# Second attention: operands turned directly behind the product of Y, first scores of a batch ahead of the last values of the batch before

### What does this kernel compute?

```python
y = ln(attn1(x) @ Wout, g_out)                  # first attention: 16 heads of 64, one shared key/value head,
                                                # a null key, causal mask, position bias
h = rms(y, n1_w)
q, k, v = rms(heads(h @ wq.T), qn_w), rms(heads(h @ wk.T), kn_w), heads(h @ wv.T)   # second attention: 16 heads of 8
p = softmax(causal(q @ k.T * 8 ** -0.5))
y2 = y + zero_first_32_columns((p @ v) @ wo.T)
out = x + y2 + zero_first_32_columns(moe(rms(y2, n2_w)))    # top 2 of 4 experts
```

### What was edited?

For batches 1 and 2, TensorE turns the operands directly behind the product of Y of the next batch instead of between the two groups of values (batch 1) or ahead of the output product of batch 0 (batch 2). The first scores of batches 1 and 2 stand ahead of the last values of the batch before instead of behind them. VectorE does the head sums and head norms of batch 1 ahead of the statistics of Y of batch 2, and writes the operands of batches 1 and 2 directly behind the statistics of the next Y. ScalarE evacuates the outputs of batches 0 and 1 behind the first two exponentials of the next batch. ScalarE also squares queries and keys from their copy in SBUF instead of from PSUM, so the PSUM pair is given back after the copy; the squares have a semaphore of their own. The order for batch 3 and the operations themselves are unchanged.

```diff
--- before.py
+++ after.py
@@ -271,7 +271,7 @@
             kx_ready root_ln root_exp root_steps q_proj qsq_ready qss_raw qss_ready qinv_ready qn_ready q_turned qt_ready
             qk_chunk qk_x exp_done px_exp px_ready mult_done late_added pv_done z_done o_evac
             zmax_done zinv_ready zinv_stored zinv_spread on_ready y_done y_parts y_stat y_var y_rstd y_norm x2_done
-            r_stat r_var r_rstd h2_ready h2_turned hT2_ready qkv_done raw_ready ln_done s64_ready r64_ready qkn_ready
+            r_stat r_var r_rstd h2_ready sq2_ready h2_turned hT2_ready qkv_done raw_ready ln_done s64_ready r64_ready qkn_ready
             v2_zeroed v2_cleared sq_x_ready s64_raw newton
             masks_ready ops_turned pair_act pair_dve qk2_chunk pv2_done o2_evac o2_turned rz2_ready ao_turned
             aoT_ready wo_done x3_done
@@ -611,10 +611,11 @@
                 if b > 1:
 
                     act.wait_ge(s["qkn_ready"], b - 1)
-                nc_.copy(qk_raw[:, b % 2], group[:, :, 0:2 * D])
+                nc_.copy(qk_raw[:, b % 2], group[:, :, 0:2 * D]).then_inc(s["pair_act"], 1)
                 if b:
                     act.wait_ge(s["s64_ready"], b)
-                nc_.activation(sq2, group[:, :, 0:2 * D], ACT.Square).then_inc(s["pair_act"], 1)
+                act.wait_ge(s["pair_act"], PAIR["p", b][2])
+                nc_.activation(sq2, qk_raw[:, b % 2], ACT.Square).then_inc(s["sq2_ready"], 1)
 
             def head_roots(b):
 
@@ -690,6 +691,8 @@
             for b in range(B):
                 chunk2(b, 0, 0)
                 chunk2(b, 0, 1)
+                if 0 < b < B - 1:
+                    evacuate2(b - 1)
                 if b < B - 1:
                     qkv_read(b + 1)
                 chunk2(b, 1, 0)
@@ -702,7 +705,8 @@
                 chunk2(b, 2, 1)
                 if b == 1:
                     turned(0)
-                evacuate2(b)
+                if b >= B - 2:
+                    evacuate2(b)
 
 
             def unit(b, n, out, func=ACT.Gelu, scale=1.0, width=512):
@@ -928,7 +932,7 @@
                 v.tensor_scalar(hT2[:], mb[:, 0:S], cols[:, C_N1:C_N1 + 1], D ** 0.5, ALU.mult, ALU.mult).then_inc(s["hT2_ready"], 1)
 
             def head_sums(b):
-                dve.wait_ge(s["pair_act"], PAIR["p", b][2])
+                dve.wait_ge(s["sq2_ready"], b + 1)
                 v.tensor_reduce(s64[:], sq2.rearrange("p t (h d) -> p t h d", d=HD), AX.X, ALU.add).then_inc(s["s64_raw"], 1)
                 dve.wait_ge(s["s64_raw"], b + 1)
                 v.tensor_scalar(v64[:], s64[:], 1.0 / HD, EPS, ALU.mult, ALU.add).then_inc(s["s64_ready"], 1)
@@ -1158,12 +1162,12 @@
                     v.scalar_tensor_tensor(dst, product_bank(n), wts[:, T * b + t, i:i + 1], dst, ALU.mult, ALU.add).then_inc(s["res_part"], 1)
                     dve.wait_ge(s["res_part"], T * E * b + n + 1)
 
-            stats_y(2)
             head_sums(1)
             head_norms(1)
+            stats_y(2)
+            operands_out(1)
             scaled_y(2)
             x2_sums(2)
-            operands_out(1)
             x2_scaled(2)
 
             x2_gain(2)
@@ -1171,10 +1175,10 @@
             head_sums(2)
             head_norms(2)
             stats_y(3)
+            operands_out(2)
             scaled_y(3)
             x2_sums(3)
             x2_scaled(3)
-            operands_out(2)
             add_attention(0)
 
             x2_gain(3)
@@ -1575,25 +1579,25 @@
             pe.wait_ge(s["hT2_ready"], 2)
             pe.wait_ge(s["y_norm"], 2)
             out_product(2)
+            turn_operands(1)
             round2(0, 2)
             values2(0, 0)
-            turn_operands(1)
+            round2(1, 0)
             values2(0, 1)
 
-            round2(1, 0)
             turn_x2(2)
             turn_outputs(0)
             project2(2)
             round2(1, 1)
             out_product(3)
+            turn_operands(2)
             round2(1, 2)
             values2(1, 0)
             turn_back(0)
-            turn_operands(2)
+            round2(2, 0)
             out_product2(0)
             values2(1, 1)
 
-            round2(2, 0)
             turn_x2(3)
             turn_outputs(1)
             project2(3)
```

### What did one profiled run look like?

How to read it: one execution, slowest core, us unless ns; L and a number is a source line. 1 busy time by engine, 2 the same in 40 slices (tenths; PEclk the granted TensorE clock), 3 DMA queues, 4 the chain that set the end, 5 groups by cost and what they waited for, 6 DMA issues and landing times.

```text
span 231.9 us, 4540 instructions
## 1 busy us (share of the span) xinstructions
PE 211.6 (91%) x1814; PEld 143.8 (62%) x1814; DVE 144.1 (62%) x310; ACT 118.3 (51%) x169; POOL 72.6 (31%) x137
## 2 busy tenths in 40 slices
PE   7879987979999999999998789978979999999995
PEld 6644354535345448445766557755666898999884
DVE  2889998628295597699780673553834464356424
ACT  2276777984672861465136447448465624224240
POOL 7564146503000680691182173200405040040000
PEclk9999999999999999999999999999999999999999
DMA  6920570000006107100704400000000000000000
GB/s 213 404 92 3 120 253 3 1 0 3 0 4 158 24 5 164 21 0 17 170 0 88 100 3 0 3 0 3 3 1 3 0 3 23 0 0 27 23 0 23
DMA packets 5920, 11.33 MB, mean 49 GB/s; under 512 B 792, under 2 KB 4988, under 8 KB 5132
## 3 DMA queue, kind: packets, MB, share of 16 engines
q1 hardware_dynamic: 5900, 11.06, 17.1%
HBM read 10.42 MB, written 0.63 MB: 48 GB/s over the span
## 4 chain that ended last, share of the span: by engine, by line
PE 66%; DVE 16%; ACT 9%; issue 4%; DMA 2%; POOL 2%; SPq 0%; ACTq 0%; DVEq 0%
PE banks L1625 14%; PE banks L1366 10%; PE banks L1334 7%; PE banks L1399 6%; PE banks L1484 5%; PE banks L1389 4%; ACT probs L634 4%; ACT probs L678 3%; PE banks L1663 3%; PE banks L1677 3%; PE banks L1488 2%; DVE qss L792 2%; PE banks L1274 2%; DMA rows<-in_rows 2%; PE banks L1429 2%
## 5 line engine op out<-in xcount | busy, mean ns | idle before, releaser
L967 DVE TENSOR_TENSOR probs<-probs,eb 128x1024 f32<-128x1024 f32 x24 | 31.1, 1336 | 3.1 <-ACT probs L634 3.0
L678 ACT ACTIVATE probs<-banks,shift 128x1024 f32<-128x1024 f32 x24 | 25.7, 1110 | 13.4 <-PE banks L1488 13.4
L634 ACT ACTIVATE probs<-banks,key_shift,kin 128x1024 f32<-128x1024 f32 x24 | 28.1, 1201 | 4.9 <-PE banks L1392 3.2
L1334 PE MATMUL banks<-qt,kT 64*128 64x512 f32 x96 | 25.9, 632 | 1.9 <-ACT probs L634 1.8
L1366 PE MATMUL banks<-probs,kvt 128*64 128x512 f32 (+1 forms) x128 | 23.3, 496 | 0.0
L464 POOL TENSOR_TENSOR o_raw<-o_raw,spread 128x256 f32<-128x256 f32 x16 | 14.2, 921 | 23.0 <-DMA spread<-softmax_inverse_sums 23.0
L1484 PE MATMUL banks<-qt 32*128 32x256 f32 (+1 forms) x256 | 13.9, 341 | 3.9 <-DVE qt L957 1.9
L1625 PE MATMUL banks<-keys_space,wb 128*128 128x256 f32 x72 | 17.3, 382 | 0.0
L1255 PE MATMUL banks<-wa,on 128*128 128x512 f32 x32 | 15.6, 605 | 1.7 <-DVE probs L800 1.2
L711 ACT ACTIVATE o_raw<-banks 128x512 f32<-128x512 f32 x12 | 7.2, 598 | 19.5 <-PE banks L1625 19.5
L1366 PEld LDWEIGHTS banks<-probs,kvt 128*64 128x64 f32 x128 | 7.8, 137 | 12.9 <-issue 12.2
(11 more groups left out here) (229 smaller groups left out, 422.2 us busy)
## 6 DMA issues: line engine op xcount, KB each, us to landing
spread<-softmax_inverse_sums SPq DMA_DIRECT2D x8, 512.0 KB, 5.7
eb<-bias_table SPq DMA_DIRECT2D x4, 512.0 KB, 6.3
wb<-in_wb SPq DMA_DIRECT2D x1, 1842.0 KB, 9.6
wa<-in_wa SPq DMA_DIRECT2D x1, 1192.0 KB, 6.5
x<-in_x SPq DMA_DIRECT2D x1, 512.0 KB, 3.6
out<-x SPq DMA_DIRECT2D x4, 128.0 KB, 1.8
rows<-in_rows SPq DMA_DIRECT2D x1, 456.0 KB, 4.6
softmax_inverse_sums<-zin SPq DMA_DIRECT2D x16, 4.0 KB
```

The costliest lines, as they stand in the source:

```text
L634: nc_.activation(pb[c], sc[:, 1024 * (c % 2):1024 * (c % 2 + 1)], ACT.Exp, bias=key_shift[:, b, k:k + 1], scale=kin[:, b, k:k + 1]).then_i ...
L678: nc_.activation(pb[2 * (0, 2, 1)[n] + i], pair_of(("s", b, n, i)), ACT.Exp, bias=shift2[:, 3:4]).then_inc(s["pair_act"], 1)
L967: v.tensor_tensor(p, p, w, ALU.mult).then_inc(s["mult_done"], 1)
L1334: last = mm(out.rearrange("p (m i) -> p m i", m=rhs.shape[1]), lhs, rhs, start=True, stop=True)
```

### How long did it take before?

| what | value |
|---|---|
| time, median of 3 runs | 233.54 us (233.43 to 233.88) |
| the profiled execution's own time | 233.65 us |
| its span in the profile | 231.9 us |
| TensorE (PE) busy | 211.6 us, 91% of the span |
| VectorE (DVE) busy | 144.1 us, 62% |
| ScalarE (ACT) busy | 118.3 us, 51% |
| GpSimd (POOL) busy | 72.6 us, 31% |
| chain that ended last | PE 66%, DVE 16%, ACT 9%, issue 4%, DMA 2%, POOL 2% |
| granted TensorE clock | 0.999 of full speed |

### What did the forecast say?

The prediction took TensorE to bound this stretch: 3.4 us of stops removed, less about 1 us coming back, plus some tenths, gave 2.8 us. It forecast 230.7 us, 8 times in 10 between 229.9 and 231.9 us.

### Faster or slower?

Faster: a run takes 1.5% less time than it did.

The changed kernel takes 230.18 us; the three runs that are compared took 229.88 to 230.19 us, against 233.43 to 233.88 us before. (The median counts a fourth execution, of 672.32 us, that the ratio leaves out.) The ratio is 0.9847, with a 95% interval from 0.9834 to 0.986: about 3.5 us faster. The forecast was 230.7 us, within 229.9 to 231.9 us.

What follows compares the result with a forecast made beforehand.

Steps and rivals of the forecast that it cites:

- The three stops: TensorE, product of Y of batch 2 to projection of batch 3: order-caused stops should go, 3.39 us in all.
- VectorE's idle 6.81 us: Ahead of the statistics of Y: head sums and norms of batch 1 fit there, so the turning should not wait.
- about the time that the exponential needs: Ahead of batch 0's first values: TensorE's early turning takes up this time, so the 1.70 us stop goes.
- what comes back: Later evacuation behind two 2.12 us exponentials: wait ahead of turned outputs grows 0.3 to 0.8 us in each of two batches.
- work that closes up where TensorE no longer stops: TensorE's work should close up by some tenths of a microsecond, an estimate without a row of its own.
- GpSimd: Normalising for batch 3's product of Y, ending at 141.4 us before, moves forward over a microsecond, expected just in time.
- The strongest way to a slower kernel: Head roots behind a ScalarE exponential, norms late, TensorE stands ahead of the turning: about 234.3 us; chance of slower 0.04.

### Why was the prediction right, and where it was not?

**The outcome.** The forecast was 2.8 us, in a range that holds the 230.18 us; measured were about 3.5 us (ratio 0.9847, 0.9834 to 0.986). The main cause: TensorE's stops between the product of Y of batch 2 and the projection of batch 3 fell from 4.23 us (1.70 + 0.56 + 0.42 + 1.13 + 0.42) to 1.00 us (0.66 + 0.34), while its busy time stayed at 211.6 us, and from the projection of batch 3 on everything ran as before, 73.0 to 73.1 us to the end. By parts: the head sums and norms of batch 1 put ahead of the statistics of Y, alone, took the kernel to 231.77 us; with the turning and the operands early too it took 231.1 us; the scores ahead of the values, with the evacuations behind the exponentials, make up the rest to 230.18 us. That is about 1.9, 0.7 and 0.9 us. Squaring from SBUF brings nothing: the changed kernel with the squares read from PSUM as before took 229.98 us.

**Right: where the stops are and that they go.** The three stops of 1.70 us (ahead of the first values of batch 0), 0.56 and 1.13 us (ahead of the first scores of batches 1 and 2), 3.39 us in all, were counted as removed, and TensorE shows none of them any more. That VectorE's idle 6.81 us have room for the head sums and norms was right: the norms end 0.88 us ahead of the statistics of Y, which wait for the product of Y.

**Wrong: why the 1.70 us went.** The prediction had TensorE's early turning fill this stop ahead of the first values of batch 0, with "about the time that the exponential needs". The stop went without any filling. The exponential was late because ScalarE, in order, stood for 4.57 us at the head roots, which waited for VectorE's head sums, which stood behind the statistics of Y and so behind the whole product of Y. With the head sums and norms alone put ahead, and the turning left where it was, the exponential started at 126.20 us instead of 130.98 us, the stop was gone, and the kernel was 1.9 us faster. The early turning and operands, put on top of it, brought the projection of batch 2 forward by a mere 0.15 us; their gain lies in the batch behind (0.77 us). The releaser in the row, an exponential, named the last link, not the first; the forecast was right here by its arithmetic, not by its mechanism.

**Mis-sized: what comes back.** The evacuation behind two exponentials was counted as a growth of 0.3 to 0.8 us in each of two batches, about 1 us in the sum. Measured are stops of 0.66 and 0.34 us in place of two of 0.42 us: 0.16 us in all. In the changed kernel with the evacuation put back ahead of the exponentials, the time was 231.19 us, one microsecond more: the exponentials started at 136.06 us instead of 133.60 us, and the projection stopped another 0.45 us for the PSUM pair that they free. What I took for a cost of the order is a condition of its gain. This is what the forecast lacked: some 0.8 us. The term for work that closes up where TensorE no longer stops, "some tenths", was right: 3.62 us were gained from the product of Y of batch 2 to the end (104.10 to 100.48 us), 3.23 us of them stops, so 0.39 us. With the measured sizes the sum is 3.39 less 0.16 plus 0.39, which is 3.62 us where the forecast had 2.8 us.

**Right, by a small margin: GpSimd.** The product of Y of batch 3 was expected just in time. Its operand is normalised by 139.72 us, and it starts at 140.10 us.

**The other side.** The strongest way to a slower kernel was that the norms come late and TensorE stands ahead of the turning, with 234.3 us. With the norms put back behind the statistics of Y in the changed kernel, TensorE stood for 3.89 us and the kernel took 235.64 us. The way was real, and the early head norms on VectorE keep the kernel from it; the size was 1.3 us low, and the clock that falls behind such a stop cost 1.6 us. What the prediction named as the reason for late norms, head roots behind an exponential on ScalarE, is there in the changed kernel too (roots at 125.71 us, behind the exponential of 124.70 us), but costs VectorE a wait of only 1.05 us, and the norms still end in time.

### What carries over to other kernels?

Where a row says that an engine waited for an exponential, ask what that exponential waited for, and go on until a wait stands that is not the work's own: here an in-order ScalarE stood behind a small operation whose input VectorE had queued behind a long product, and moving one line of VectorE's order was worth about half of the gain. An order change on one engine often holds only with its partners: the scores ahead of the values cost 6.8 us without the early norms and operands, brought nothing without the later evacuation, and 0.9 us with both. Try such a change in parts, since a part can be worthless (here the squares) and another can be all that the others stand on.

### What did the runs show of the hardware?

I had not counted on TensorE's clock in a kernel that shows it at full speed throughout. In the changed kernel with the head sums and norms of batch 1 put back behind the statistics of Y (235.64 us), TensorE stood from 128.72 to 132.61 us. The stretches around this stop of 3.89 us (us, busy time of PE, PEld, DVE, ACT and POOL with counts, granted clock, DMA share, GB/s):

```profile
...
128.60:132.60 4.00, 0.12 (x2) 0.00 (x0) 2.94 (x11) 1.51 (x3) 0.89 (x2) 1.00 0.39 80
132.60:134.00 1.40, 1.39 (x12) 1.16 (x16) 0.70 (x2) 0.00 (x0) 0.00 (x0) 0.79 0.02 6
134.00:136.00 2.00, 2.00 (x16) 0.80 (x8) 1.93 (x5) 0.29 (x1) 0.00 (x0) 0.50 0.00 0
136.00:138.00 2.00, 2.00 (x37) 1.15 (x40) 0.88 (x3) 1.83 (x2) 0.97 (x3) 0.79 0.04 8
138.00:140.00 2.00, 2.00 (x32) 1.24 (x36) 0.90 (x1) 0.66 (x1) 2.00 (x3) 1.00 0.00 0
...
```

The granted clock is still 1.00 during the stop and falls only after TensorE has started again: it is 0.50 (1.2 of 2.4 GHz) from 134 to 136 us, where TensorE is busy all the time, and 1.00 again from 138 us on. The third chunk of scores of batch 0 (133.19 to 136.03 us) took 2.84 us from their start to that of the values, against 1.62 us in the changed kernel (129.03 to 130.65 us), and the values behind them 1.80 instead of 1.44 us: a stop of 3.89 us cost 1.6 us more. The kernel with only the scores put ahead of the values and the evacuations behind the exponentials (240.43 us) shows the lower clock too: 0.50 from 138 to 140 us, behind a stop of 2.00 us that ended at 136.12 us, and 0.50 from 156 to 160 us, behind one of 3.28 us that ended at 156.10 us. Its last values of batch 0 took from 137.76 to 140.48 us, 2.72 us instead of 1.44 us. Stops of 1.70 and 0.56 us in the kernel before left the clock at 1.00. What else decides it none of these runs shows. The Trainium skill ("TensorE: Matmul & The Clock Gate", section "Part 1: The HAM clock gate") says that the array has these two speeds and falls to the lower one when it idles; the traces agree, with 0.50 behind the stops of 2.00, 3.28 and 3.89 us.
